# Early loads and constants for an attention stage, and two PSUM places for its first scores

**Profile.** The page is one execution under the profiler, slowest core; times in us unless marked ns, Lnnn a source line. Parts: engine busy times, 40 slices in busy tenths (PEclk is TensorE's granted clock), DMA queues, the critical chain, the costliest instruction groups (busy, mean ns, idle before and its releaser), DMA issues. The chain is left out here.

```text
span 4543.7 us, 78374 instructions
## 1 busy us (share of the span) xinstructions
PE 4104.4 (90%) x22836; PEld 3136.3 (69%) x22836; DVE 3542.4 (78%) x6469; ACT 3164.8 (70%) x3382; POOL 1501.7 (33%) x3835
## 2 busy tenths in 40 slices
PE   8997699997979999999797999979995789998996
PEld 7884566665656666666565666656663778878996
DVE  5555799999989999999998999999994543335455
ACT  1220799997979999999797999979993234440002
POOL 0000355553535554554353555535550300000000
PEclk9998699998989999999898999989997889999998
DMA  5442112201111120211111202202101742325335
GB/s 179 160 149 73 44 28 49 50 27 43 29 44 40 40 50 27 50 47 30 43 37 35 50 27 51 47 22 50 29 22 50 218 121 108 115 90 189 94 95 177
DMA packets 253451, 321.43 MB, mean 71 GB/s; under 512 B 105936, under 2 KB 237360, under 8 KB 247792
## 3 DMA queue, kind: packets, MB, share of 16 engines
q1 hardware_dynamic: 241168, 286.83, 22.3%
q0 software_dynamic: 4832, 19.40, 1.3%
q10 hardware_dynamic: 6912, 9.44, 0.6%
HBM read 202.04 MB, written 113.54 MB: 69 GB/s over the span
## 5 line engine op out<-in xcount | busy, mean ns | idle before, releaser
L880 ACT ACTIVATE marks<-scores,now 128x2304 fp8e5<-128x2304 f32 x864 | 1915.0, 2216 | 63.0 <-DVE scores L950 51.3
L811 PE MATMUL ps_o<-probs,vals 128*65 128x384 f32 x3456 | 1272.2, 491 | 53.1 <-ACT probs L887 53.1
L777 PE MATMUL ps_s<-keys,q_rows 128*128 128x384 f32 x3456 | 798.1, 367 | 51.1 <-DVE scores L950 31.2
L950 DVE TENSOR_SCALAR_CACHE_REDUCE scores<-ps_s 128x1152 f32<-128x1152 f32 x576 | 774.3, 1344 | 88.0 <-PE ps_s L777 85.6
L790 PE MATMUL ps_t<-q_cols,keys 128*128 128x384 f32 x1728 | 790.6, 457 | 15.0 <-issue 15.0
L973 DVE MAX8 segment_top<-low 128x8 f32<-128x576 f32 x1152 | 785.5, 739 | 0.4
L966 DVE SCALAR_TENSOR_TENSOR low<-marks,scores 128x2304 f32<-128x2304 fp8e5 x288 | 735.1, 2553 | 20.5 <-issue 17.7
L811 PEld LDWEIGHTS ps_o<-probs,vals 128*65 128x65 f32 x3456 | 428.3, 137 | 422.2 <-issue 329.1
L887 ACT ACTIVATE probs<-ps_t 128x768 f32<-128x768 f32 x864 | 694.8, 804 | 34.7 <-PE ps_t L801 34.6
L777 PEld LDWEIGHTS ps_s<-keys,q_rows 128*128 128x128 f32 x3456 | 608.9, 195 | 94.4 <-issue 40.4
L793 PE MATMUL ps_t<-q_cols,keys_one 66*128 66x384 f32 x1728 | 587.9, 340 | 0.0
(11 more groups left out here) (254 smaller groups left out, 6883.5 us busy)
## 6 DMA issues: line engine op xcount, KB each, us to landing
scratch_h<-h SPq DMA_DIRECT2D x16, 2304.0 KB, 7.6
h_raw<-scratch_h SPq DMA_DIRECT2D x192, 192.0 KB, 2.4
q_rows<-scratch_q_hi SPq DMA_DIRECT2D x192, 96.0 KB, 2.4
q_rows<-scratch_q_lo SPq DMA_DIRECT2D x192, 96.0 KB, 2.5
q_cols<-scratch_q_hi SPq DMA_DIRECT2D x192, 96.0 KB, 2.4
x_raw<-in_x POOLq DMA_DIRECT2D x12, 768.0 KB, 5.3
scratch_q_hi<-part_hi SPq DMA_DIRECT2D x48, 192.0 KB, 1.9
scratch_q_lo<-part_lo SPq DMA_DIRECT2D x48, 192.0 KB, 1.9
```

The lines of the kernel that those rows point to most:

```text
L777: last = nc.tensor.matmul(ps_s[:, c, 0:UQ], q_rows[:, u % 2, part, j * P:(j + 1) * P], keys[:, u // UNITS_PER_HEAD % 2, (h * 3 + c) * UQ:( ...
L811: last = nc.tensor.matmul(ps_o[0:D + 1, 0:UQ], vals[:, head, 2 * p + c], probs[:, (u * CHUNK_PAIRS + p) % 2, c], start=p == 0 and c == 0, ...
L880: nc.scalar.activation(marks[:, u % RING * UNIT + j], kept_scores(u, j), ACT.Sign, bias=now[:, u % RING, j, 0:1], scale=-1.0, accum_out=co ...
L950: nc.vector.tensor_scalar(kept_scores(u, j)[:, h * (N // 2):(h + 1) * (N // 2)].rearrange("p (c x) -> p c x", c=3), ps_s[:, :, 0:UQ], 1.0, ...
```

**Timings so far.**

| what | value |
|---|---|
| median of three runs | 4543.67 us |
| the profiled execution: time, span | 4545.42 us, 4543.7 us |
| TensorE busy, of the span | 4104.4 us, 90% |
| VectorE busy | 3542.4 us, 78% |
| ScalarE busy | 3164.8 us, 70% |
| GpSimd busy | 1501.7 us, 33% |
| mean granted TensorE clock | 0.955 |

**Task.**

```python
q, k, v = heads(conv1x1(x, Wq, bq)), heads(conv1x1(x, Wk, bk)), heads(conv1x1(x, Wv, bv))   # 8 heads of 64
scores = einsum('bhnd,bhmd->bhnm', q, k) * 64 ** -0.5
kth = top_k(scores, 128)[0][..., -1:]
attn = softmax(where(scores >= kth, scores, finfo.min))
o = conv1x1(einsum('bhnm,bhmd->bhnd', attn, v), Wo, bo) + x
h1 = relu(batchnorm(conv1x1(o, W1, b1)))
out = batchnorm(conv1x1(h1, W2, b2)) + o
```

**Patch.** Buffers, semaphores and loads of `attend` that its beginning needs move to an object `Ahead`, made before `guess`. `guess` now issues the loads of the first head's keys and values and of two units' queries at its start, from SyncE; GpSimd and ScalarE set the attention's constants there, which VectorE and GpSimd had set at the start of `attend`. To leave room, `q_near` lies in the buffer of `scores0`, and `gram` and `ksum` in that of `probs`. For the first three units (`u < APART`) the odd halves of the scores are made in three of the four banks of the transposed scores, so that TensorE waits for the copy of the half before last rather than of the last one.

```diff
+        @block.sync
+        def _(sp):
+            ahead.load_head(sp, t, 0, None)
+            ahead.load_rows(sp, t, 0, 0)
+            ahead.load_rows(sp, t, 1, 0)
...
+            pool.wait_ge(unit_made, 2)
+            nc.gpsimd.memset(ahead.low[:], 1.0).then_inc(constants, 1)
+            nc.gpsimd.memset(ahead.unit[:], 0.0).then_inc(constants, 1)
+            pool.wait_ge(constants, 2)
+            nc.gpsimd.affine_select(out=ahead.unit[:], in_=ahead.unit[:], compare_op=ALU.not_equal, fill=1.0, base=0,
+                                    pattern=[[-1, P]], channel_multiplier=1).then_inc(constants, 1)
+            nc.gpsimd.memset(ahead.vals[:, :, :, D:D + 1], 1.0)
...
+            pool.drain()
...
         @block.scalar
         def _(act):
+            act.wait_ge(constants, 3)
+            nc.scalar.activation(ahead.unit8[:], ahead.unit[:], ACT.Copy, saturate=False)
+            nc.scalar.activation(ahead.round_unit[:], ahead.unit[:], ACT.Copy)
+            nc.scalar.activation(ahead.minus_unit[:], ahead.unit[:], ACT.Copy, scale=-1.0)
+            for slot in range(2):
+                nc.scalar.activation(ahead.keys_one[D:D + 2, slot], ahead.low[D:D + 2], ACT.Copy)
             act.wait_ge(var_done, 1)
...
+APART = 3
...
-        ps_t = [ctx.enter_context(nc.psum_tensor(f"ps_t{i}", [P, 2, 512], F32)) for i in range(2)]
+        ps_pairs = ctx.enter_context(nc.psum_tensor("ps_pairs", [P, 4, 512], F32))
+        ps_t = [ps_pairs[:, 0:2], ps_pairs[:, 2:4]]
...
+        def score_banks(u, half):
+            return ps_pairs[:, 0:3] if u < APART and half % 2 else ps_s[:]
...
-                if k == -2:
-                    load_head(0, None)
-                    load_queries(q_rows, rows_loaded, 0, None)
-                    load_queries(q_rows, rows_loaded, 1, None)
...
-            pe.wait_ge(pool_set, 3)
-            pe.wait_ge(constants, 8)
...
-                pe.wait_ge(kept.sem, upto(kept, u, 2 * UNIT, half - 1, turn))
+                if u >= APART:
+                    pe.wait_ge(kept.sem, upto(kept, u, 2 * UNIT, half - 1, turn))
+                elif u or half > 1:
+                    pe.wait_ge(kept.sem, kept.upto(u * 2 * UNIT + half - 2))
...
-                        last = nc.tensor.matmul(ps_s[:, c, 0:UQ], q_rows[:, u % 2, part, j * P:(j + 1) * P],
+                        last = nc.tensor.matmul(score_banks(u, half)[:, c, 0:UQ], q_rows[:, u % 2, part, j * P:(j + 1) * P],
...
-            nc.vector.memset(vals[:, :, :, D:D + 1], 1.0).then_inc(constants, 1)
-            nc.vector.memset(segment_top[:, :, SEGMENTS], -0.25)
-            nc.vector.memset(low[:], 1.0).then_inc(constants, 1)
...
-                                        ps_s[:, :, 0:UQ], 1.0, None, ALU.mult, ALU.max,
+                                        score_banks(u, half)[:, :, 0:UQ], 1.0, None, ALU.mult, ALU.max,
...
+            q_near = first_scores[:].rearrange("p r n -> p (r n)").bitcast(BF16).rearrange("p (b n) -> p b n", n=N)
+            sums = probs[:].rearrange("p n c x -> p (n c x)")
...
             project(nc, t, gram, ksum, q_near)
-                guess(nc, q_near, gram, ksum, first_t, span)
-        attend(nc, t, first_t, span)
+            ahead = Ahead(nc, ctx)
+            guess(nc, t, q_near, gram, ksum, first_t, span, ahead)
+            attend(nc, t, first_t, span, first_scores, probs, ahead)
```

More of the change, by code:

```diff
@@ L322, in _, with guess @@
             over_chunks(dve, window, own, IN_TURN * (2 * KT + 1 + UNIT))
-def guess(nc, q, gram, ksum, first_t, span):
+def guess(nc, t, q, gram, ksum, first_t, span, ahead):
     ctx = ExitStack()
@@ L354, in guess @@
         items = [(n, i) for n in range(PAIRS) for i in range(CHUNKS)]
+        constants = sem("constants")
+        @block.sync
[3 more added lines that the diff above has]
+            ahead.load_rows(sp, t, 1, 0)
         @block.gpsimd
@@ L361, in _ @@
                                     pattern=[[-1, ROWS]], channel_multiplier=1).then_inc(unit_made, 1)
+            pool.wait_ge(unit_made, 2)
[5 more added lines that the diff above has]
+            nc.gpsimd.memset(ahead.vals[:, :, :, D:D + 1], 1.0)
+            nc.gpsimd.memset(ahead.segment_top[:, :, SEGMENTS], -0.25)
+            nc.gpsimd.memset(ahead.one_each[:], 1.0)
+            nc.gpsimd.memset(ahead.minus_one[:], -1.0)
+            nc.gpsimd.memset(ahead.slope[:], 1.0 / FIRST_COUNT)
+            nc.gpsimd.iota(ahead.ranks[:], pattern=[[0, UNIT], [1, DEPTH]], base=0, channel_multiplier=0,
+                           allow_small_or_imprecise_dtypes=True)
+            pool.drain()
         @block.tensor
@@ L457, with __init__, load_head, load_rows @@
 NEAR_TILES = UNIT - 1
+APART = 3
 CHUNK_PAIRS = TILES // 2
-def attend(nc, t, first_t, span):
+class Ahead:
+    def __init__(self, nc, ctx):
+        sb = lambda name, shape, dt=F32: ctx.enter_context(nc.sbuf_tensor(name, shape, dt))
+        sem = lambda name: ctx.enter_context(nc.semaphore(name))
+        stream = lambda name, credit=0, step=1: Stream(sem(name), credit, step)
+        self.keys = sb("keys", [P, 2, N], F32R)
+        self.keys_one = sb("keys_one", [D + 2, 2, N], F32R)
+        self.vals = sb("vals", [P, 2, TILES, D + 1])
+        self.q_rows = sb("q_rows", [P, 2, 2, UQ], F32R)
+        self.low = sb("low", [P, N])
+        self.unit = sb("unit", [P, P])
+        self.unit8 = sb("unit8", [P, P], FP8)
+        self.minus_unit = sb("minus_unit", [P, P], BF16)
+        self.round_unit = sb("round_unit", [P, P], F32R)
+        self.segment_top = sb("segment_top", [P, UNIT, SEGMENTS + 1, 8])
+        self.ranks = sb("ranks", [P, UNIT, DEPTH])
+        self.minus_one, self.slope = sb("minus_one", [P, UNIT]), sb("slope", [P, UNIT])
+        self.one_each = sb("one_each", [P, 1])
+        self.keys_loaded = [stream(f"keys_loaded{i}", 0, 48) for i in range(2)]
+        self.vals_loaded = [stream(f"vals_loaded{i}", 0, 16) for i in range(2)]
+        self.rows_loaded = [stream(f"rows_loaded{i}", 0, 64) for i in range(2)]
+    def load_head(self, sp, t, h, turn):
+        hh = h if turn is None else turn * 2 + h
+        for part, name in enumerate(("k_hi", "k_lo")):
+            sp.dma_start(self.keys[part * D:(part + 1) * D, h % 2].bitcast(F32), t[name][bass.ds(hh * D, D), :]).then_inc(self.keys_loaded[h % 2].sem, 16)
+        sp.dma_start(self.keys_one[0:D, h % 2].bitcast(F32), t["k_hi"][bass.ds(hh * D, D), :]).then_inc(self.keys_loaded[h % 2].sem, 16)
+        sp.dma_start(self.vals[:, h % 2, :, 0:D], t["v"].rearrange("b h n d -> (b h n) d")[bass.ds(hh * N, N), :].rearrange("(c p) d -> p c d", p=P)).then_inc(self.vals_loaded[h % 2].sem, 16)
+    def load_rows(self, sp, t, u, head):
+        cols = u % UNITS_PER_HEAD * UQ
+        for part, copy, name in ((0, 0, "q_hi"), (0, 1, "q_hi"), (1, 0, "q_lo"), (1, 1, "q_lo")):
+            sp.dma_start(self.q_rows[copy * D:(copy + 1) * D, u % 2, part].bitcast(F32),
+                         t[name][bass.ds(head * D, D), cols:cols + UQ]).then_inc(self.rows_loaded[u % 2].sem, 16)
@@ L473, in attend @@
+def attend(nc, t, first_t, span, first_scores, probs, ahead):
     ctx = ExitStack()
@@ L477, in attend @@
         stream = lambda name, credit=0, step=1: Stream(sem(name), credit, step)
[L478 to L481, removed]
+        keys, keys_one, vals, q_rows = ahead.keys, ahead.keys_one, ahead.vals, ahead.q_rows
+        keys_loaded, vals_loaded, rows_loaded = ahead.keys_loaded, ahead.vals_loaded, ahead.rows_loaded
+        low, segment_top, ranks = ahead.low, ahead.segment_top, ahead.ranks
+        unit8, minus_unit, round_unit = ahead.unit8, ahead.minus_unit, ahead.round_unit
+        minus_one, slope, one_each = ahead.minus_one, ahead.slope, ahead.one_each
         q_cols = sb("q_cols", [P, 2, 2, UQ], F32R)
-        scores = [sb(f"scores{j}", [P, KEPT_RINGS[j], N]) for j in range(UNIT)]
+        scores = [first_scores] + [sb(f"scores{j}", [P, KEPT_RINGS[j], N]) for j in range(1, UNIT)]
         marks = sb("marks", [P, SLOTS, N], FP8)
         steep_marks = sb("steep_marks", [P, 2, N], BF16)
[L486 to L491, removed]
         out_rows = sb("out_rows", [D + 1, UQ])
@@ L498, in attend @@
         ends = sb("ends", [P, RING, UNIT, 2, 2])
-        minus_one = sb("minus_one", [P, UNIT])
         minus_max = sb("minus_max", [P, UNIT])
@@ L504, in attend @@
         origin, gain = sb("origin", [P, UNIT, 2]), sb("gain", [P, UNIT])
-        slope = sb("slope", [P, UNIT])
         far, move = sb("far", [P, UNIT]), sb("move", [P, UNIT])
-        segment_top = sb("segment_top", [P, UNIT, SEGMENTS + 1, 8])
         rest = sb("rest", [P, UNIT, SEGMENTS * 8])
@@ L511, in attend @@
         off = sb("off", [P, 2, UNIT, DEPTH])
-        ranks = sb("ranks", [P, UNIT, DEPTH])
         hit_value = sb("hit_value", [P, UNIT, DEPTH])
@@ L527, in attend @@
         all_verdict = sb("all_verdict", [1, UNIT + 1], I32)
-        one_each = sb("one_each", [P, 1])
         above_now = sb("above_now", [P, UNIT])
```

(32 more changed lines are left out.)

**Outcome.** Run time went down by 0.8%.

| kernel | median, us | against the kernel before measured beside it |
|---|---|---|
| before | 4545.57 (4539.95 to 4548.27) | |
| with the change | 4508.14 (4506.19 to 4511.77) | ratio 0.992, interval 0.9905 to 0.9935: 37.4 us less |

The interval stands for 29.5 to 43.2 us. The profiled execution with the change took 4507.74 us, its span is 4506.1 us (4543.7 before), its mean granted clock 0.961 (0.955 before).

What follows compares the result with a forecast made beforehand. The prediction took a chain of latencies to bound the start and ScalarE the full pipeline. With 28 to 31 us less at VectorE's first search and 1 us taken off, 4543.7 - 29.5 gave about 4514 us, 4508 to 4524 in 8 of 10.

Steps and rivals of the forecast that it cites:

- The earlier start: Between guess and the first scores: with loads and constants already there, first score matmul at about 434.8 us, 14.3 us less.
- moved constants cost nothing, since ScalarE and GpSimd idle in guess: In guess: setting the attention's constants there on ScalarE and GpSimd, idle at that time, adds no time.
- The toll of 1 us: In guess: 1 us taken off the gain for the early loads slowing the fetch of instructions.
- The two places: First units' scores: a half's step falls from some 3.8 us to 2.3 at clock 0.50, or 1.45 at full clock.
- a second place brings next to nothing once VectorE is busy throughout: Window after VectorE's first search: VectorE is busy 22.99 of 23 us, so the second place brings nothing more.
- the earlier start is kept whole: Full pipeline after the filling: bound by ScalarE, busy 294.39 of 295 us, which keeps an earlier start whole.
- Its own terms: VectorE's first search from 494.8 us to about 463.5 with full clock, 467 without: 28 to 31 us less; 1 us off.
- nothing else would move: Outside the start of attention: no further gain was counted; the sum took only 29.5 us off 4543.7.
- The strongest way to the other side: First head's 2.4 MB delays guess's code; 15 later head loads each 3 us worse: near 4560 us; slower by over 0.2%: 0.02.

**Why the prediction was right in its main mechanism and short in its size.**

The main cause of the 37.4 us is that the attention's pipeline fills 30.9 us sooner: VectorE makes the first masks at 501.6 instead of 532.5 us. Two independent parts make up nearly all of it, each measured alone: the first score matmul starts 11.7 us sooner, and from there to VectorE's first search it takes 18.0 us less. The last 1.2 us lie between the search and the masks, where the stall shrank from 5.56 to 4.58 us. The rest of the 37.4 us lies mostly in stages that the change does not touch (4.9 to 6.1 us), and its cause is open.

- **The earlier start.** The prediction let the first score matmul, once loads and constants are there, start 14.3 us sooner, at 434.8 us. It came 11.7 us sooner, at 437.4. The transfers had been the last wait (until 449.1 us), and it went away wholly: the matmul now follows 1.2 us after the last VectorE work of `guess`. But that work ended at 436.2 instead of 433.0 us: `guess` lasted 1.6 us longer, and it began 1.6 us later. That start differs between traces: 385.2 to 385.9 us in the three of kernels with late loads, 385.9 to 386.8 in the five with early ones. So the second 1.6 us are in part chance, and whether the change adds to them isn't shown. Early loads and constants alone, with all scores in one place, gave 16.4 us: 12.3 at the first masks, and 4.8 in the untouched last stages.
- **The step "moved constants cost nothing, since ScalarE and GpSimd idle in guess" was wrong.** An idle GpSimd is not free where VectorE works: beside its set of 128x2304 elements, VectorE's scaling of the covariance took 1.97 instead of 0.42 us. With the constants back in the attention stage, and the loads still early, it took 0.42 us and `guess` its old 47.8 us. The toll of 1 us that the prediction laid on the loads for slowing the fetch of instructions has no run behind it: with the loads early and the constants late `guess` kept its length. That a loss of about this size came all the same, from the constants, was luck.
- By the Trainium skill (SBUF — State Buffer, "Who interferes with whom"), GpSimd shares a pair of SBUF ports with VectorE, an instruction of VectorE such as `tensor_scalar` may need that pair, and whichever of the two comes second is blocked outright. The trace agrees: the scaling ends 0.42 us, its own undisturbed length, after GpSimd's set ends.
- **The two places.** The prediction had 28.7 us from the first score matmul to VectorE's first search if the full clock came, and some 3.5 us more if not. The clock came, and it was 27.7 us in the first trace and 28.6 in the second, against 45.7 before. Two places alone, on the kernel before, gave 19.8 us: 19.1 at the first masks and next to nothing in the last stages. The gain is two effects in one: the copy hides behind the matmuls, and the unbroken matmuls bring the clock from 0.50 to 1.00, so that a half costs 1.44 us (VectorE's copy, now the bound) instead of 3.8. How the 18 us divide between the two no run shows. With early loads but one place the clock stayed at 0.50, though TensorE had been idle for only 4.3 us ahead of the first score matmul; with two places and late loads it rose after 18.6 us of idle time.
- **What follows.** That a second place brings next to nothing once VectorE is busy throughout held: with two units instead of three in two places the first masks came 1.95 us later, of which 0.9 us was the chance of the clock's rise and about 1 us the lost place. That the earlier start is kept whole also held: from the first masks to the attention's end it is 2936.6 us against 2937.2.
- **The size.** The measured 4508.1 us lies at the very edge of the predicted 4508 to 4524. The prediction summed to 29.5 us, and the filling of the pipeline measured 30.9. Its own terms give 30.3 us with the full clock and 26.8 without, each with the toll of 1 us taken off; how they were weighed into 29.5 it doesn't say. The step that was mis-sized is that nothing else would move. The stages after the attention, which the change doesn't touch, took 1067.8 instead of 1073.9 us in the first two traces and 1069.1 instead of 1074.0 in the second two: 4.9 to 6.1 us. With the 1.4 us of the filling that is most of the 7.9 us missed. Two places alone left them at 1073.8 us, and every kernel with the early loads had 1067.8 to 1070.6. So this part goes with the early loads and the shared buffers. Its cause is open. In the last convolution, up to 3 us, it shows as a second spell at a clock of 0.50 about 39 us into the stage: from 39 to 47 us the granted clock was 0.57 before, 0.79 or 1.00 with the change, and the rest of the stage (nine tenths of its matmuls) took the same 359.7 us each time. In the output projection (182.1 us before, 179.3 and 178.3 with the change) it builds up over the whole stage, and no single wait was found that carries it. A later or earlier place in time does not explain it alone: two places alone and early loads alone ended their attention at 3450.6 and 3455.6 us, and their last stages still took 1073.8 and 1069.2 us. Whether something in how the program lies does it wasn't tried.
- The strongest way to the other side, that each of the 15 later head loads would meet the check behind VectorE's search 3 us worse, did not come: the first such stall, ahead of the first masks, shrank from 5.56 to 4.58 us, and from the first masks to its end the attention took no longer.

**What to carry to other kernels.**

At the start of a pipelined stage look for the chain of latencies rather than for a busy engine: loads, constants and the first product each had their own few us, and the next one to wait for showed itself only when the one before was gone (transfers until 449.1 us, then constants at 440.8, then only VectorE's start at 437.4). A second place for a producer's result is worth more than the overlap where it makes TensorE's work unbroken, since the clock then doubles too (0.50 to 1.00 here); it was worth about 1 us for the unit whose scores were made while the consumer was busy throughout. Work moved to an idle GpSimd is to be laid beside stretches in which VectorE waits or sets memory, not beside a scaling from SBUF to SBUF (1.97 instead of 0.42 us here); other instructions of VectorE weren't tried beside it.

**What the runs showed of the hardware.**

- GpSimd's set of 128x2304 fp32 elements (2.03 us) held back VectorE's `tensor_scalar` from SBUF to SBUF until its end, but not VectorE's own sets of memory, which took 0.17 us inside it.
- The clock rose to 2.4 GHz at different points of the same code: with the whole change 2.9 us after the first score matmul in one execution and 5.8 us in another. It was 3.7 us with two places alone, 4.5 with the constants late and 5.8 with two units in two places. By the Trainium skill (TensorE: Matmul & The Clock Gate, "What's actually happening"), the hardware's watch over TensorE's activity doesn't start with the kernel, so the point of the rise shifts from run to run. These traces agree: the two executions of the whole change needed 27.7 and 28.6 us from the first score matmul to the first search.
- Twelve transfers beside `guess` (the first head's and two units' queries, 3.1 MB by their shapes) left its length at 47.8 us.
- Stages that a change doesn't touch can still differ by 5 us, reproducibly (1074 against 1069 us here), while within one kernel the attention from its first masks to its end differed by 3.3 and 4.5 us between two executions. A difference of a few us in the time of such a kernel is no proof of a mechanism without the checkpoints of the trace.
